# Scores through four PSUM banks, the maximum search through three single banks

## The chip, the cores and the metric

One Trainium2 chip, one program on its 8 cores. Every core computes the keys and values of all 4096 tokens and the output of its own 512 tokens, so the cores do the same work side by side. The metric is the device time of the slowest core, in microseconds (us).

## What is computed

One pre-norm layer on x of shape 4096 x 256 in fp32: attention with 16 heads of 16 dimensions over keys and values that a convolution of stride 2 halves to 2048, then a feed-forward layer with ternary weights.

```python
xn = layernorm(x)
q = xn @ q_w.T + q_b
xd = conv1d(xn, conv_w, stride=2, padding=1, per channel) + conv_b
k, v = xd @ k_w.T + k_b, xd @ v_w.T + v_b
att = softmax(einsum('bhnd,bhmd->bhnm', q, k) / 4)
x = x + einsum('bhnm,bhmd->bhnd', att, v) @ out_w.T + out_b
h = bitlinear(layernorm(x), w_fc) + gate * low_rank(layernorm(x))
x = x + bitlinear(relu(h) ** 2, w_proj)
```

The softmax subtracts the true maximum of each query row. This kernel finds it with a search of its own: all scores are computed once with less precise operands for their row maximum alone, and a second time in full, with the maximum subtracted inside the matmul.

## The kernel before

The order of the work is written out by hand for each engine, in five functions: `tensor` (TensorE), `vector` (VectorE, DVE), `scalar` (ScalarE, ACT), `gpsimd` (POOL) and `sync` (the DMA queue SP). Engines wait for one another on semaphores only.

**Steps.** The attention of a core is cut into 8 blocks of 256 queries and 4 heads, and each block into 8 steps of 256 keys, 64 steps in all. In a step TensorE does, in this order: four score matmuls of 256 columns (`score_pair(step, 0)`, L557; they fill two banks of 512 columns), one search unit (`max_scores`, L530), eight matmuls of probabilities by values of the step before (`times_v`, L575), and then the same three once more with `score_pair(step, 1)`. A stretch from one search unit to the next is called a half step below. ScalarE takes the exponential of each filled score bank (`exponentials`, L1183), two banks in a half step, and VectorE reduces each search unit (`reduce_max`, L878). The search runs ahead of the attention, 128 units in all: 20 of them before step 0, mixed into the key and value projections (L478, L486, L506) and transposes (L467), and then 2 in each of the steps 0 to 53. At a step's end stand smaller jobs by the tables `WEIGHT_STEPS` and `TAIL_STEPS`: transposed feed-forward weights (L605, L606, then `lower_w1`, L933, on VectorE), the division by the softmax sums, the output projection of the first 256 tokens, and, once per block, `combine_max` and `split_max` (L889 to L901) on VectorE.

**Search unit.** A unit is 128 queries by 512 keys for two heads: two matmuls (called halves here) that use different rows of the array and write the two banks of one PSUM tensor `wide`. There are two such tensors, used in turn. TensorE may start unit n once `s_max` says that unit n-2 is reduced, and VectorE reduces a unit with one instruction over 128 x 1024 elements that gives two maxima per row:

```python
if n >= 2:
    e.wait_ge(s_max, n - 1)
ins = e.matmul(wide[n % 2][:, half_rows * BANK:(half_rows + 1) * BANK], ...)
if j: ins.then_inc(s_unit, 1)
```

**Score banks.** All other PSUM results share single banks by `BankTable`, filled in while the program is built: `lend(key)` gives the bank that was lent longest ago, and the TensorE function `lend` then waits until that bank's former user is done (`s_exp` for a score bank, `s_emptied` or `s_direct` for others). Until step 54 the table has `RING_BANKS` = 0, 1, 3 for this. Bank 2 collects the sums of `times_v`. Banks 4 to 7, `LATE_BANKS`, belong to the search until step 54 and join the table then. In the opening, before the search begins, all eight are lent. So a score in an undisturbed half step waits for the exponential of the score three before it.

## Time and profile before

| | us |
|---|---|
| median of 3 runs | 355.08 (354.4 to 355.65) |
| the profiled execution, its own time | 355.12 |
| its span on the slowest core (core 6) | 353.5 |
| spans of the eight cores | 349.2 to 353.5 |

| engine | busy us | share |
|---|---|---|
| TensorE, matmuls | 310.3 | 88% |
| VectorE | 226.8 | 64% |
| ScalarE | 209.4 | 59% |
| GpSimd | 109.0 | 31% |

The span starts with the core's first instruction. Matmul ends are modelled, so TensorE shows as busy where short waits lie between matmuls; the starts of the matmuls tell more than the busy time. The run has three stages: the opening up to about 111 us (layer norm, convolution, projections, the first 20 search units), the steps with search from there to 292 us, and after it the last ten steps and the closing layers.

### The profile page before, as it was taken

How to read it: one execution, taken by the hardware profiler on the slowest of the kernel's cores; microseconds unless marked ns; L12 is line 12 of the kernel's file. 1: busy time of each engine (PE TensorE's matmuls, PEld its weight loads, DVE VectorE, ACT ScalarE, POOL GpSimd, SP SyncE). 2: the span in 40 equal slices, each digit the busy share in tenths (PEclk: the TensorE clock that was granted, in tenths of full speed). 3: DMA queues.
4: the chain of work that ended last, by engine and by line, in shares of the span. 5: the costliest groups of instructions: out<-in, count | busy, mean ns of one | idle time of the engine just before them, and what ended most of it. 6: DMA issues, size and time to landing. Idle time of an engine off the chain costs nothing.

```text
span 353.5 us, 7914 instructions; the slowest of 8 cores (349.2 to 353.5 us)
## 1 busy us (share of the span) xinstructions
PE 310.3 (88%) x2400; PEld 171.3 (48%) x2400; DVE 226.8 (64%) x375; ACT 209.4 (59%) x407; POOL 109.0 (31%) x115
## 2 busy tenths in 40 slices
PE   0578539799778999999999999999999999998995
PEld 0534413345324555455555555444446446546895
DVE  0689862677466548888778877878877882010235
ACT  0079843322125556877877776878786786884122
POOL 1134251200000002288666600581068323451000
PEclk9989958989889999999999999999999999999999
DMA  6950350028478811000000001000100000000000
GB/s 148 319 183 20 89 122 31 0 59 166 103 180 198 184 33 45 3 19 18 17 16 18 3 1 61 3 2 10 53 3 5 2 2 2 2 2 0 32 3 30
DMA packets 13211, 19.28 MB, mean 55 GB/s; under 512 B 1812, under 2 KB 6628, under 8 KB 13172
## 3 DMA queue, kind: packets, MB, share of 16 engines
q1 hardware_dynamic: 12592, 18.43, 20.2%
q8 instruction: 22, 0.36, 0.4%
q10 hardware_dynamic: 580, 0.35, 0.4%
q14 instruction: 17, 0.14, 0.2%
HBM read 14.05 MB, written 4.46 MB: 52 GB/s over the span
## 4 chain that ended last, share of the span: by engine, by line
PE 74%; DVE 9%; issue 5%; ACT 4%; POOL 3%; DMA 3%; ACTq 0%; DVEq 0%; POOLq 0%
PE bank L575 18%; PE bank L557 14%; PE wide L530 11%; PE bank L486 6%; PE bank L506 5%; PE bank L478 3%; DMA qw<-q_wT 3%; DVE stats L796 2%; PE wide L671 2%; PE bank L433 2%; PE bank L606 2%; PE bank L605 2%; PE bank L678 2%; PE wide L557 2%; DVE maxes L878 1%
## 5 line engine op out<-in xcount | busy, mean ns | idle before, releaser
L878 DVE TENSOR_REDUCE maxes<-wide 128x2 f32<-128x1024 f32 x128 | 154.0, 1223 | 28.1 <-PE wide L530 26.7
L1183 ACT ACTIVATE ring<-bank 128x512 f32<-128x512 f32 x231 | 125.5, 597 | 34.8 <-PE bank L557 34.3
L575 PE MATMUL bank<-ring,values 128*17 128x256 f32 x1024 | 79.9, 385 | 2.6 <-ACT ring L1183 1.7
L557 PE MATMUL bank<-queries,keys 50*128 50x256 f32 x462 | 65.8, 331 | 1.8 <-DVE k_split L829 0.9
L530 PE MATMUL wide<-keys,queries 48*128 48x512 f32 x256 | 60.3, 465 | 6.4 <-DVE xd L871 3.3
L557 PEld LDWEIGHTS bank<-queries,keys 50*128 50x128 f32 x462 | 41.1, 184 | 44.0 <-issue 41.6
L530 PEld LDWEIGHTS wide<-keys,queries 48*128 48x128 f32 x256 | 26.3, 186 | 21.6 <-issue 18.7
L575 PEld LDWEIGHTS bank<-ring,values 128*17 128x17 f32 x1024 | 17.4, 95 | 32.1 <-issue 29.9
L1356 POOL TENSOR_SCALAR prep<-prep,wstats 128x256 f32<-128x256 f32 (+1 forms) x12 | 13.7, 1141 | 57.4 <-DVE wstats L921 48.7
L486 PE MATMUL bank<-xd,kw 128*64 128x512 f32 (+1 forms) x32 | 20.8, 792 | 6.3 <-DVE xd L871 6.3
L433 PE MATMUL bank<-ident 128*128 128x128 f32 x86 | 12.2, 304 | 13.2 <-DMA qw<-q_wT 13.2
L1347 POOL TENSOR_TENSOR rstd<-meanvar,half 128x4 f32<-128x4 f32 (+1 forms) x11 | 10.7, 972 | 42.2 <-DVE meanvar L804 42.2
L1462 POOL TENSOR_TENSOR own<-own,ob_all 128x1024 f32<-128x1024 f32 x1 | 2.4, 2373 | 67.0 <-DVE ob_all L940 67.0
L433 PEld LDWEIGHTS bank<-ident 128*128 128x128 f32 x86 | 11.7, 218 | 13.3 <-issue 13.2
L1151 ACT ACTIVATE k_split<-bank,cols 64x512 fp32r<-64x512 f32 (+1 forms) x8 | 5.5, 685 | 19.3 <-PE bank L486 19.3
L478 PE MATMUL bank<-xd,spread 128*128 128x512 f32 x32 | 15.5, 624 | 1.3 <-POOL xd L1352 1.3
L506 PE MATMUL bank<-vw,xd 128*128 128x256 f32 x64 | 16.4, 401 | 0.1
L1183 ACT ACTIVATE ring<-wide 128x512 f32<-128x512 f32 x25 | 13.4, 602 | 4.8 <-PE wide L557 4.6
L1352 POOL TENSOR_TENSOR xd<-xd,tap 128x512 f32<-128x512 f32 x8 | 9.3, 1179 | 20.7 <-DVE xd L871 20.7
L1358 POOL TENSOR_SCALAR prep<-prep,wstats 128x256 f32<-128x256 f32 (+1 forms) x12 | 14.0, 1164 | 2.0 <-POOL prep L1356 2.0
L908 DVE RECIPROCAL rden<-sums 128x8 f32<-128x8 f32 x8 | 1.6, 197 | 20.0 <-ACT sums L1209 20.0
L829 DVE SCALAR_TENSOR_TENSOR k_split<-bank,cols,k_split 64x512 fp32r<-64x512 f32 (+1 forms) x8 | 5.9, 743 | 12.9 <-ACT k_split L1151 12.9
(150 smaller groups left out, 375.2 us busy)
## 6 DMA issues: line engine op xcount, KB each, us to landing
x_early<-x SPq DMA_DIRECT2D x4, 512.0 KB, 11.2
x_late<-x SPq DMA_DIRECT2D x4, 512.0 KB, 13.8
k_parts<-k_split SPq DMA_DIRECT2D x8, 256.0 KB, 3.7
keys<-k_parts SPq DMA_DIRECT2D x16, 128.0 KB, 4.1
keys<-k_parts SPq DMA_DIRECT2D x8, 256.0 KB, 4.9
k_parts<-k_split SPq DMA_DIRECT2D x8, 128.0 KB, 4.5
prep<-w_fc SPq DMA_DIRECT2D x8, 128.0 KB, 2.0
prep<-w_proj SPq DMA_DIRECT2D x2, 512.0 KB, 3.5
```

The costliest lines, as they stand in the source:

```text
L433: e.matmul(banks[PV_BANK][:, 0:P], ident[:, :], ident[:, :])
L478: ins = e.matmul(bank, spread[:, 1, k, hp, :], xd[:, s, k, :], start=(k == 0), stop=(k == KC - 1))
L486: ins = e.matmul(bank[0:end - first, :], kw[:, k, first:end], xd[:, s, k, :], start=(k == 0), stop=(k == KC - 1))
L506: ins = e.matmul(bank[:, j * C:(j + 1) * C], xd[:, s, k, kt * P:(kt + 1) * P], vw[:, k, :], start=(k == 0), stop=(k == KC - 1))
L530: ins = e.matmul(wide[n % 2][:, half_rows * BANK:(half_rows + 1) * BANK], queries[rows, q // QT, hp, q % QT * P:(q % QT + 1) * P], keys[ro ...
L557: ins = e.matmul(lent_banks[r][:, i * nq * P:(i + 1) * nq * P], keys[rows, hp, kt * P:(kt + 1) * P], queries[rows, q0 // QT, hp, :])
L575: ins = e.matmul(pv[32 * g:32 * g + VW, :], values[:, kt, BLOCKS[b][0] * G + g, :], probs[(G * step + g) % RING][:, i * CH:(i + 1) * CH], ...
L878: e.tensor_reduce(maxes[:, BLOCKS[b][0], q, 2 * gp:2 * gp + 2, at], wide[n % 2][:, :].rearrange("p (j n) -> p j n", j=2), AX_X, ALU.max) \
L1183: e.activation(probs[n % RING], banks[USE["s", n][0]], ACT.Exp).then_inc(s_exp, 1)
L1347: e.tensor_tensor(rstd[:, at], meanvar[:, at, 1], half[:, 0:n], ALU.pow).then_inc(s_rstd, 1)
L1356: e.tensor_scalar(t1, w, wstat[:, 1:2], None, ALU.is_gt).then_inc(s_tern, 1)
L1358: e.tensor_scalar(t2, w, wstat[:, 2:3], None, ALU.is_lt).then_inc(s_tern, 1)
```

## The change

Scores and all other lent results use four banks (0, 1, 3, 4) until step 54. The search uses the three banks 5, 6 and 7, one for each half: half u of the search (unit n has the halves 2n and 2n+1) writes bank 5 + u % 3 and counts `s_unit` by itself; VectorE reduces each half with its own instruction over 128 x 512 elements, and counts `s_max` each time. TensorE still waits once per unit, ahead of its first half: with u = 2n that wait is for `s_max` >= u - 1, that is, for the first half of unit n-1, whose bank the second half of unit n needs. The numbers of matmuls and of score columns stay as they are. VectorE has 256 reductions where it had 128. In the changed kernel L534 is the search matmul, L883 the reduction, and other lines lie one to five lines further down.

```diff
-        psum = [ctx.enter_context(nc.psum_tensor(f"bank{i}", [P, BANK], F32)) for i in range(4)]
-        wide = [ctx.enter_context(nc.psum_tensor(f"wide{i}", [P, 2 * BANK], F32)) for i in range(2)]
-        banks = [p[:, :] for p in psum] + [w[:, j * BANK:(j + 1) * BANK] for w in wide for j in range(2)]
+        psum = [ctx.enter_context(nc.psum_tensor(f"bank{i}", [P, BANK], F32)) for i in range(8)]
+        banks = [p[:, :] for p in psum]
...
-        RING_BANKS = (0, 1, 3)
-        LATE_BANKS = (4, 5, 6, 7)
+        RING_BANKS = (0, 1, 3, 4)
+        LATE_BANKS = (5, 6, 7)
...
+        SEARCH = len(LATE_BANKS)
...
-                    e.wait_ge(s_max, len(UNITS))
+                    e.wait_ge(s_max, 2 * len(UNITS))
...
-                        if n >= 2:
-                            e.wait_ge(s_max, n - 1)
+
+                        if u >= SEARCH:
+                            e.wait_ge(s_max, u - 1)
                         else:
-                            for key in search_after[2 * n:2 * n + 2]:
+                            for key in search_after[u:u + 2]:
                                 emptied(key)
+                            if u + 1 >= SEARCH:
+                                e.wait_ge(s_max, u - 1)
                     rows = slice(ROW_TILE * half_rows, ROW_TILE * half_rows + SPLIT)
-                    ins = e.matmul(wide[n % 2][:, half_rows * BANK:(half_rows + 1) * BANK],
-                                   queries[rows, q // QT, hp, q % QT * P:(q % QT + 1) * P], keys[rows, hp, at * SK:(at + 1) * SK])
-                    if j:
-                        ins.then_inc(s_unit, 1)
+                    e.matmul(banks[LATE_BANKS[u % SEARCH]],
+                             queries[rows, q // QT, hp, q % QT * P:(q % QT + 1) * P],
+                             keys[rows, hp, at * SK:(at + 1) * SK]).then_inc(s_unit, 1)
...
-                for n in range(first, end):
+                for u in range(2 * first, 2 * end):
+                    n, j = divmod(u, 2)
                     b, q, gp, at = UNITS[n]
-                    e.wait_ge(s_unit, n + 1)
-                    e.tensor_reduce(maxes[:, BLOCKS[b][0], q, 2 * gp:2 * gp + 2, at],
-                                    wide[n % 2][:, :].rearrange("p (j n) -> p j n", j=2), AX_X, ALU.max) \
-                        .then_inc(s_max, 1)
+                    head = 2 * gp + 1 - j
+                    e.wait_ge(s_unit, u + 1)
+                    e.tensor_reduce(maxes[:, BLOCKS[b][0], q, head:head + 1, at], banks[LATE_BANKS[u % SEARCH]],
+                                    AX_X, ALU.max).then_inc(s_max, 1)
...
-                e.wait_ge(s_max, last + 1)
+                e.wait_ge(s_max, 2 * (last + 1))
```

The instructions of TensorE, ScalarE, GpSimd and SP keep their order; what moves is which bank each uses, and so what it waits for. First, TensorE in the opening, at the first two search units (L530, now L534) and the key projection behind them (L486, now L487). Before:

```order
L530 MATMUL wide<-keys,queries 128x512 [waits s_direct,s_emptied4,s_emptied5]
L530 MATMUL wide<-keys,queries 128x512
L530 MATMUL wide<-keys,queries 128x512 [waits s_direct,s_emptied6,s_emptied7]
L530 MATMUL wide<-keys,queries 128x512
L486 MATMUL bank<-xd,kw 64x512 [waits s_emptied0]
L486 MATMUL bank<-xd,kw 64x512
```

Now:

```order
L534 MATMUL bank<-keys,queries 128x512 [waits s_direct,s_emptied5,s_emptied6]
L534 MATMUL bank<-keys,queries 128x512
L534 MATMUL bank<-keys,queries 128x512 [waits s_direct,s_emptied7,s_max]
L534 MATMUL bank<-keys,queries 128x512
L487 MATMUL bank<-xd,kw 64x512 [waits s_emptied2]
L487 MATMUL bank<-xd,kw 64x512
```

The second unit now waits for a reduction of the first (`s_max`), and the projection uses bank 2 in place of bank 0, which VectorE's `add_next_tap(2, 0)` empties.

Second, TensorE somewhat later, from the fifth search unit over a key projection (L486, now L487) to the sixth and seventh unit and the first values (L506, now L507). Before:

```order
L530 MATMUL wide<-keys,queries 128x512 [waits s_direct,s_max]
L530 MATMUL wide<-keys,queries 128x512
L486 MATMUL bank<-xd,kw 128x512 [waits s_emptied1]
L486 MATMUL bank<-xd,kw 128x512
L530 MATMUL wide<-keys,queries 128x512 [waits s_direct,s_max]
L530 MATMUL wide<-keys,queries 128x512
L530 MATMUL wide<-keys,queries 128x512 [waits s_direct,s_max]
L530 MATMUL wide<-keys,queries 128x512
L506 MATMUL bank<-vw,xd 128x256 [waits s_emptied3,s_const_v]
```

Now:

```order
L534 MATMUL bank<-keys,queries 128x512 [waits s_direct,s_max]
L534 MATMUL bank<-keys,queries 128x512
L487 MATMUL bank<-xd,kw 128x512 [waits s_direct]
L487 MATMUL bank<-xd,kw 128x512
L534 MATMUL bank<-keys,queries 128x512 [waits s_direct,s_max]
L534 MATMUL bank<-keys,queries 128x512
L534 MATMUL bank<-keys,queries 128x512 [waits s_direct,s_max]
L534 MATMUL bank<-keys,queries 128x512
L507 MATMUL bank<-vw,xd 128x256 [waits s_emptied2,s_const_v]
```

The projection waited for `add_next_tap(3, 0)` (bank 1) and now waits for an older user of bank 4, `split_direct_keys(2, 1)`; the wait for `s_max` has the same name in both, but another value.

Third, VectorE in steps 11 to 13, with a division (L908, L911), the scales and low parts of a weight (L917 to L933) and a combination (L889). Before:

```order
L878 TENSOR_REDUCE maxes<-wide 128x2 x4
L908 RECIPROCAL rden<-sums 128x8
L911 TENSOR_TENSOR attn<-sums,rden 128x2x64
L878 TENSOR_REDUCE maxes<-wide 128x2 x2
L917 TENSOR_SCALAR wstats<-wstats 128x1
L920 TENSOR_SCALAR wstats<-wstats 128x1
L921 TENSOR_SCALAR wstats<-wstats 128x1
L933 TENSOR_TENSOR w_lo<-w_whole,w_hi 128x2x128
L878 TENSOR_REDUCE maxes<-wide 128x2 x2
L889 TENSOR_REDUCE maxs<-maxes 128x8
```

Now:

```order
L883 TENSOR_REDUCE maxes<-bank 128x1 x8
L912 RECIPROCAL rden<-sums 128x8
L915 TENSOR_TENSOR attn<-sums,rden 128x2x64
L883 TENSOR_REDUCE maxes<-bank 128x1 x4
L921 TENSOR_SCALAR wstats<-wstats 128x1
L924 TENSOR_SCALAR wstats<-wstats 128x1
L925 TENSOR_SCALAR wstats<-wstats 128x1
L937 TENSOR_TENSOR w_lo<-w_whole,w_hi 128x2x128
L883 TENSOR_REDUCE maxes<-bank 128x1 x4
L893 TENSOR_REDUCE maxs<-maxes 128x8
```

Each reduction has become two; what stands between them has not moved.

## Rows read from the trace of the kernel before

**Rows 1.** The page: span, and the chain that ended last by line.

```profile
span 353.5 us, 7914 instructions; the slowest of 8 cores (349.2 to 353.5 us)
...
PE bank L575 18%; PE bank L557 14%; PE wide L530 11%; PE bank L486 6%; PE bank L506 5%; PE bank L478 3%; DMA qw<-q_wT 3%; DVE stats L796 2%; PE wide L671 2%; PE bank L433 2%; PE bank L606 2%; PE bank L605 2%; PE bank L678 2%; PE wide L557 2%; DVE maxes L878 1%
```

**Rows 2.** Busy time by stretch: us, length, each engine busy (instructions), PEclk, DMA.

```profile
69.40:72.80 3.40, 3.40 (x9) 1.49 (x8) 1.41 (x2) 0.69 (x1) 1.01 (x1) 0.50 0.06 14
...
111.40:291.80 180.40, 178.18 (x1627) 93.27 (x1626) 142.00 (x183) 134.09 (x273) 75.33 (x74) 1.00 0.12 29
```

**Rows 3.** Timeline, steps without side jobs: start us, duration, engine, line, operation, count.

```profile
246.22 0.51 PE L530 MATMUL wide<-keys,queries 48*128 48x512 f32 x2
...
251.24 2.50 DVE L878 TENSOR_REDUCE maxes<-wide 128x2 f32<-128x1024 f32 x2 [0.23 <-PE wide L530]
...
251.96 0.45 PE L530 MATMUL wide<-keys,queries 48*128 48x512 f32 x2
252.27 1.09 ACT L1183 ACTIVATE ring<-bank 128x512 f32<-128x512 f32 x2 [0.36 <-PE bank L557]
252.33 0.63 PE L575 MATMUL bank<-ring,values 128*17 128x256 f32 x8
252.89 0.59 PE L557 MATMUL bank<-queries,keys 50*128 50x256 f32 x4
253.39 0.51 PE L530 MATMUL wide<-keys,queries 48*128 48x512 f32 x2
...
254.00 2.46 DVE L878 TENSOR_REDUCE maxes<-wide 128x2 f32<-128x1024 f32 x2 [0.27 <-PE wide L530]
254.38 0.50 PE L557 MATMUL bank<-queries,keys 50*128 50x256 f32 x4
254.72 0.40 PE L530 MATMUL wide<-keys,queries 48*128 48x512 f32 x2
```

**Rows 4.** Timeline, the last units ahead of step 0.

```profile
98.99 0.73 PE L530 MATMUL wide<-keys,queries 48*128 48x512 f32 x4
...
99.60 1.23 DVE L878 TENSOR_REDUCE maxes<-wide 128x2 f32<-128x1024 f32 x1 [0.83 <-PE wide L530]
100.75 0.74 DVE L829 SCALAR_TENSOR_TENSOR k_split<-bank,cols,k_split 128x512 fp32r<-128x512 f32 x1
100.98 0.50 PE L530 MATMUL wide<-keys,queries 48*128 48x512 f32 x2 [1.25 <-DVE maxes L878]
101.40 2.35 DVE L878 TENSOR_REDUCE maxes<-wide 128x2 f32<-128x1024 f32 x2
102.77 0.51 PE L530 MATMUL wide<-keys,queries 48*128 48x512 f32 x2 [1.29 <-DVE maxes L878]
```

**Rows 5.** Instructions that write the tile maxes: duration ns min/median/max.

```profile
L878 DVE TENSOR_REDUCE maxes<-wide x128: 1205/1226/1229, 49.1 to 292.4; 128x2 f32<-128x1024 f32 x128
L889 DVE TENSOR_REDUCE maxs<-maxes x8: 185/186/190, 92.5 to 293.8; 128x8 f32<-128x32 f32 x8
```

**Rows 6.** Timeline, the half step behind one of the eight weight jobs.

```profile
188.83 0.39 PE L530 MATMUL wide<-keys,queries 48*128 48x512 f32 x2
...
189.40 0.58 DVE L933 TENSOR_TENSOR w_lo<-w_whole,w_hi 128x256 fp32r<-128x256 f32 x1 [0.34 <-ACT w_whole L1226]
...
189.90 1.21 DVE L878 TENSOR_REDUCE maxes<-wide 128x2 f32<-128x1024 f32 x1
190.44 0.50 PE L530 MATMUL wide<-keys,queries 48*128 48x512 f32 x2
```

**Rows 7.** Timeline, VectorE around the combination of block 1.

```profile
131.03 2.45 DVE L878 TENSOR_REDUCE maxes<-wide 128x2 f32<-128x1024 f32 x2 [2.32 <-PE wide L530]
...
134.33 2.36 DVE L878 TENSOR_REDUCE maxes<-wide 128x2 f32<-128x1024 f32 x2
```

**Rows 8.** Timeline, VectorE's division of one block.

```profile
152.69 0.20 DVE L908 RECIPROCAL rden<-sums 128x8 f32<-128x8 f32 x1
152.99 0.29 DVE L911 TENSOR_TENSOR attn<-sums,rden 128x128 f32<-128x128 f32 x1
153.20 2.35 DVE L878 TENSOR_REDUCE maxes<-wide 128x2 f32<-128x1024 f32 x2
```

**Rows 9.** Timeline, the half steps at the output projection of the first tokens.

```profile
274.65 0.39 PE L530 MATMUL wide<-keys,queries 48*128 48x512 f32 x2
...
276.67 3.49 DVE L878 TENSOR_REDUCE maxes<-wide 128x2 f32<-128x1024 f32 x3
```

**Rows 10.** Timeline, TensorE at the key projection ahead of the sixth search unit.

```profile
68.10 2.46 PE L486 MATMUL bank<-xd,kw 128*128 128x512 f32 x4 [2.14 <-DVE xd L871]
```

## The prediction

> **What bounds the kernel now.** I read the chain of waits first [rows 1]: nearly all of it is TensorE, and the three lines of a half step (L575, L557, L530) lead it; reductions hardly appear. The busy times by stretch [rows 2] then show the steps with search, 180.4 us of the span: VectorE is busy for 142.0 of them, ScalarE for 134.1, and TensorE shows as all busy at the full granted clock. Busy time cannot say more, so I read starts of matmuls in a stretch without side jobs [rows 3]. From 246.22 to 254.72 lie six half steps, 1.42 us each. That is also the mean of all 79 half steps of this stage that hold nothing but the three lines; the other 28 hold a side job of TensorE. The half step from 253.39 to 254.72 takes 1.33 (0.99 to the next scores, 0.34 from there to the unit), with no wait in it that I can find. The one before it, 251.96 to 253.39, takes 1.43: the four score matmuls start at 252.89, and the search unit comes 0.50 later where 0.34 is enough (254.38 to 254.72). The two exponentials run from 252.27 to 253.36, so the first ends at about 252.86, and the second score bank of this half step is the one that it empties. This is the wait that a fourth ring bank takes away. VectorE waits in each of these steps for TensorE (0.23 and 0.27), so it is not the bound here, but it is close: back to back its reductions start 1.13 apart (two in 2.35, one lasts 1.22) [rows 4, 5].
>
> **What becomes of the search's wait.** This decides the forecast. Before, unit n waits for the reduction of unit n-2; two units can be under way. Now it waits for the first half of unit n-1, and its round trip is:
> - matmul start to start of the reduction: 98.99 to 99.60 [rows 4], 0.60. Both halves of a unit run side by side on the array (two matmuls in 0.50), so the first half is not ready earlier.
> - the reduction of 128 x 512. No row shows it. A reduction of 1024 elements lasts 1.226, one of 32 lasts 0.186 [rows 5]: 1.05 ns an element, and 0.69 for 512. The ends: 0.57, half of the 1.13 from one full reduction to the next, as if an instruction cost nothing of itself; and 0.74, the two-input instruction on 512 elements [rows 4]. I take 0.69, since it is the same operation.
> - its end to the next unit's start: 99.60 + 1.23 = 100.83 to 100.98, 0.15; again at 102.77 [rows 4].
>
> Together 1.44, of which I take 1.43 as the sums of rounded numbers run high (ends 1.32 and 1.49). A half step without waits takes 1.33 [rows 3], so the new wait ends last in it. The ring's wait is then gone, with or without the fourth bank, because ScalarE needs 1.09 of 1.43.
>
> **The sum, steps with search.**
> - 79 plain half steps: 79 x (1.43 - 1.42) = +1. The gain of the ring and the loss in the search cancel here.
> - VectorE's other work used to hide in the depth of two units. Undisturbed, the second half now ends 0.60 + 0.59 + 0.69 = 1.88 (0.59 is 0.69 less the 0.10 by which full reductions overlap) after a unit's start and the next unit is ready at 2.03; whatever VectorE inserts beyond 0.15 delays the next unit, and TensorE with it, all of it, as units follow each other through this wait.
> - Eight weight jobs [rows 6]: L933 waits for ScalarE and TensorE and ends at 189.98; the unit of 188.83 is long ready. Its first half is reduced from 189.90 to 190.59, and the next unit starts at 190.74, 1.91 after the last, in place of 1.43: 8 x 0.48 = +3.8.
> - Seven combinations [rows 7]: the reduction ahead ends at 133.48, the next begins at 134.33, 0.85. The next but one unit then comes at 1.88 + 0.85 + 0.69 + 0.15 = 3.57 instead of 2 x 1.43: +0.71. That holds for three of them (steps 5, 13, 29); in two (37, 45) side matmuls of some 0.6 leave 0.2 of it; one falls on a weight job and one on the search's end. +2.5.
> - Five divisions clear of a weight job [rows 8]: from 152.69 to 153.20, 0.4 to 0.5 beyond the reductions, 0.3 each: +1.5.
> - The output projection [rows 9]: VectorE comes back at 276.67; 276.67 + 0.69 + 0.15 = 277.51 for a unit that followed 274.65 by 2.86 and would by 1.43: +1.4.
> - Three chains of scales (steps 9, 31, 42), six or three tiny instructions that wait for ScalarE. They are part of the 10 to 20 us of VectorE's other work (142.0 busy [rows 2], less 108 reductions of 1.226 or 1.13 [rows 4, 5]); I put 0.8 on each, an estimate between 0 and 1.5: +2.5.
>
> That is +13 in all; bounds +5 (with 1.33, below which the natural length counts, 79 x 0.10 = 8 less) and +18 (with 1.49, 79 x 0.06 = 5 more).
>
> **The opening.** Five times units stand next to each other on TensorE. Before, they start within 0.34 and 0.73 covers four matmuls [rows 4]; now 1.43 apart, +1.2 for each of four places between 62 and 86 us, and +1.1 for the last four units ahead of step 0, where 98.99 to 102.77 becomes 4.9. Against it stand waits that other banks take away: the projection at 68.10 idles 2.14 for VectorE's tap [rows 10], the one behind the first two units about 0.7 for another (0.74 for an instruction of that kind [rows 4]), and the clock, which stood at half for the 3.4 us behind that idle time [rows 2] and cost up to 1.7, may hold. 4.8 + 1.1 - 2.1 - 0.7 - 1.7 = +1.4; bounds -1.5 and +6 (no clock regained). Behind step 54 nothing changes: both kernels wait there for the last reduction, and the ring then has seven banks in both.
>
> Sum: +13 + 1.4 = +14.4. The profiled execution took 355.12, the median is 355.08, so **369.5 us**, 4% slower. VectorE gets 128 more instructions; a half starts 0.59 after the other where a pair took 1.13, some +0.05 each pair. That alone costs nothing, as VectorE has 1.43 for 1.18.
>
> The Trainium skill, page "VectorE: DVE Perf Modes", section on the TRN2 errata, gives a PSUM read 120 cycles on top of one per element at 0.96 GHz. By that a half would take 0.66 and 1024 elements 1.19, where the trace has 1.226; the turnaround would be 1.40 and the sum some 3 us lower.
>
> **Rivals.**
> - *The finer cut pays off (faster).* In the steps with search the score waits vanish and the first half, reduced early, lets the next unit in on time. For it: the ring wait is real [rows 3], and VectorE had idle time. It needs a turnaround of 1.24 or less, that is a half reduced in 0.49, below the 0.53 that 1.05 ns an element takes without any fixed part. All 79 half steps would then take 1.24 at best (252.33 less 251.96, 0.56 and 0.34 make 1.27 where nothing waits): 79 x 0.18 = -14, **341 us**. It decides below 1.33, where the search's wait stops to bind. Chance 0.07. "Perfetto Trace Analysis", section "Optimizing Scalar/DVE Operations", in the Trainium skill has the rule for it: where such an engine isn't saturated but leaves bubbles on others, smaller instructions let work finish sooner. In this trace the bubble is not behind the reductions but behind the exponentials.
> - *A draw.* A half's reduction frees its bank after 0.58, the turnaround is 1.33, plain half steps gain 8 less 1 and the side jobs and the opening take it back: **356 us**. Against it: both waits in rows 4 begin only after the full 1.23. Chance 0.08, half of it within 0.3% (which a measurement of this kernel can hardly tell from no change).
> - *Side jobs stay hidden.* TensorE's own side jobs give VectorE back its lag, and only the opening and a third of those terms remain: **362 us**. Chance 0.18.
> - *Longer turnaround and a colder opening.* A half takes 0.74, the turnaround is 1.48, +5 in the steps, and the longer idle times of TensorE ahead of step 0 bring another 3.4 us at half clock, +1.7: **376 us**. Chance 0.15.
> - The forecast: 0.52, its own range 365 to 373.
>
> Faster 0.09, same 0.04, slower 0.87. The range 359 to 377 leaves out the first two rivals and the far edge of the last.
>
> **What would show it.** Right: L883 with a median near 0.69 us; L534 at 1.43 us apart in plain steps, with idle time of TensorE ahead of it put down to VectorE's maxes, tens of times where there were three; no wait for an exponential between the score matmuls; 1.9 behind weight jobs; step 0 some 1 to 2 us later; the last 60 us unchanged. Wrong: plain half steps of 1.33 or less, or reductions under 0.6, would point to the first two rivals; if the difference lay before 111 us, the turnaround would not be the cause.

## The result, and the profile after

The changed kernel takes 381.37 us (median of 4 runs, 379.5 to 383.73), the kernel before 354.82 beside it: a ratio of 1.0726, 95% interval 1.0659 to 1.0793. It is 7.3% slower. The forecast was 369.5 with a range up to 377, so the sign was right and the size was not: the result is 4 us above the range. In some executions, of any kernel, one die runs at a lower granted clock and takes longer; the ratio here rests on the other two of the four (381.87 and 379.5), and of e1 below only one such execution is left, so it has no ratio.

The page of the changed kernel: span, granted clock in 40 slices, chain of waits by line, and the groups of the reduction and of the search matmul (busy us and mean ns, then idle time before them and what ended most of it).

```profile
span 380.2 us, 8170 instructions; the slowest of 8 cores (369.1 to 380.2 us)
...
PEclk9988969999979999999995675999999889999999
...
PE bank L578 16%; PE bank L534 12%; PE bank L560 11%; DVE maxes L883 7%; PE bank L487 4%; PE bank L507 4%; PE bank L674 3%; DMA qw<-q_wT 3%; PE bank L479 3%; DVE stats L799 2%; PE bank L609 2%; PE bank L608 2%; PE bank L434 2%; PE bank L681 2%; ACT ring L1187 1%
...
L883 DVE TENSOR_REDUCE maxes<-bank 128x1 f32<-128x512 f32 x256 | 164.8, 685 | 40.3 <-PE bank L534 33.2
...
L534 PE MATMUL bank<-keys,queries 48*128 48x512 f32 x256 | 64.8, 494 | 26.7 <-DVE maxes L883 23.3
```

Two things have changed against [rows 1]. The reduction has gone from 1% to 7% of the chain, and TensorE now sits idle for 26.7 us ahead of search matmuls (6.4 before), 23.3 of them put down to L883. And the clock row has a hole near its middle (5, 6, 7, 5): TensorE runs at a lower clock in the steps.

Where the time lies is read from busy time by stretch on the slowest core, core 3 (columns as in [rows 2]), cut at the starts of units 22 and 127, and from two stretches within the steps.

```profile
0.00:113.80 113.80, 75.62 (x257) 38.24 (x257) 72.36 (x184) 43.96 (x73) 19.93 (x27) 0.91 0.48 121
113.80:318.50 204.70, 192.82 (x1627) 93.64 (x1626) 150.18 (x288) 134.19 (x273) 75.28 (x74) 0.90 0.10 24
318.50:380.20 61.70, 54.58 (x519) 39.97 (x517) 14.67 (x32) 31.01 (x61) 13.74 (x14) 0.99 0.03 10
...
198.50:215.60 17.10, 17.10 (x103) 7.57 (x102) 9.11 (x18) 8.38 (x20) 8.45 (x11) 0.50 0.01 2
...
222.40:239.50 17.10, 17.06 (x102) 7.67 (x102) 9.96 (x20) 7.82 (x16) 0.00 (x0) 0.50 0.10 32
```

The same stretch of the steps on core 7, the fastest:

```profile
114.40:307.50 193.10, 180.11 (x1629) 88.58 (x1628) 149.73 (x288) 133.88 (x273) 75.58 (x74) 0.98 0.11 26
```

And on core 3 of the kernel before:

```profile
107.70:289.60 181.90, 179.51 (x1627) 93.40 (x1626) 142.07 (x183) 134.07 (x273) 75.42 (x74) 0.99 0.13 30
```

Core 3 went from 351.6 to 380.2: opening 107.7 to 113.8 (+6.1), steps 181.9 to 204.7 (+22.8), rest 62.0 to 61.7. Over the eight cores the mean of the opening went from 108.4 to 113.5 (+5.1). But the slowest core of before was core 6, whose opening was 111.4 long: from slowest core to slowest core, which is the metric, the opening gives +2.4 and the steps +24.3. The two kernels issue the same matmuls in the steps, yet core 3 of the changed one needs 11.6 us more for them than core 7. The difference is time at a granted clock of 0.50, that is 1.2 GHz instead of 2.4. Per core:

| core | steps, us | of it at half clock | steps less 0.34 x that |
|---|---|---|---|
| 0 | 197.1 | 17.1 | 191.3 |
| 1 | 193.1 | 6.8 | 190.8 |
| 2 | 202.6 | 35.4 | 190.6 |
| 3 | 204.7 | 41.0 | 190.8 |
| 4 | 201.1 | 34.4 | 189.4 |
| 5 | 202.5 | 35.4 | 190.5 |
| 6 | 197.0 | 17.1 | 191.2 |
| 7 | 193.1 | 6.8 | 190.8 |
| before, all but core 3 | 180.4 to 180.6 | 0 | 180.5 |

The 0.34 comes from the rows: a plain half step takes 1.41 us at full clock (below) and 2.14 at half, so a microsecond at half clock does the work of 0.66. With it the eight cores agree on 189.4 to 191.3, most on about 190.8. The steps thus lost 10.3 us at full clock, for which the forecast had 13, and the clock took another 14 on the slowest core, for which it had nothing.

The full-clock part, core 7. Plain half steps:

```profile
148.46 0.49 PE L534 MATMUL bank<-keys,queries 48*128 48x512 f32 x2
...
149.86 0.50 PE L534 MATMUL bank<-keys,queries 48*128 48x512 f32 x2
...
151.28 0.51 PE L534 MATMUL bank<-keys,queries 48*128 48x512 f32 x2
```

1.40 and 1.42 apart; most plain half steps of this core read 1.41. Behind a weight job:

```profile
181.67 0.39 PE L534 MATMUL bank<-keys,queries 48*128 48x512 f32 x2
...
182.24 0.43 DVE L937 TENSOR_TENSOR w_lo<-w_whole,w_hi 128x256 fp32r<-128x256 f32 x1 [1.28 <-ACT w_whole L1230]
182.60 1.27 DVE L883 TENSOR_REDUCE maxes<-bank 128x1 f32<-128x512 f32 x2
...
183.42 0.49 PE L534 MATMUL bank<-keys,queries 48*128 48x512 f32 x2 [0.37 <-DVE maxes L883]
```

Behind a combination:

```profile
226.37 0.49 PE L534 MATMUL bank<-keys,queries 48*128 48x512 f32 x2
...
227.00 0.18 DVE L893 TENSOR_REDUCE maxs<-maxes 128x8 f32<-128x32 f32 x1 [0.17 <-DVE maxes L883]
...
227.67 1.29 DVE L883 TENSOR_REDUCE maxes<-bank 128x1 f32<-128x512 f32 x2
...
228.51 0.50 PE L534 MATMUL bank<-keys,queries 48*128 48x512 f32 x2 [0.65 <-DVE maxes L883]
```

At the output projection:

```profile
289.15 0.39 PE L534 MATMUL bank<-keys,queries 48*128 48x512 f32 x2
...
291.16 1.29 DVE L883 TENSOR_REDUCE maxes<-bank 128x1 f32<-128x512 f32 x2
...
292.00 0.50 PE L534 MATMUL bank<-keys,queries 48*128 48x512 f32 x2 [1.47 <-DVE maxes L883]
```

In each the chain is the same: VectorE does something else, the first reduction starts late, and the next unit starts 0.82 to 0.84 behind the start of that reduction (182.60 to 183.42, 227.67 to 228.51, 291.16 to 292.00), the reduction's 0.68 and its 0.14 to 0.16 of signal.

Now the clock. Core 3, TensorE, around the start of the first long stretch at half clock, and the unit at which the second begins:

```profile
197.29 0.51 PE L560 MATMUL bank<-queries,keys 50*128 50x256 f32 x4
198.35 0.65 PE L534 MATMUL bank<-keys,queries 48*128 48x512 f32 x2 [0.55 <-DVE maxes L883]
198.93 1.05 PE L578 MATMUL bank<-ring,values 128*17 128x256 f32 x8
...
222.44 0.80 PE L534 MATMUL bank<-keys,queries 48*128 48x512 f32 x2 [0.36 <-DVE maxes L883]
```

The unit at 198.35 has waited 0.55 for the reduction behind a weight job, and the eight matmuls behind it take 1.05 where they take 0.63 at full clock. The second long stretch, from 222.40, begins in the same way, at a unit that waited 0.36 behind a weight job. In it a plain half step takes 2.13 or 2.14, and nothing waits for VectorE: TensorE is its own bound there, 17.06 to 17.10 of the 17.10 us busy. So the slower clock hides the search's wait and costs more than it. In the steps of this core 22 search units and one score matmul wait, 0.2 to 1.5 us each and 11.8 us in sum.

### The profile page after: what moved, and what is told of

It reads as the page before. It is cut to its first block, busy times and chain, and to the rows that moved or that the text cites. A ratio compares the mean times of both kernels' runs of the same rounds, so it can differ in the third digit from the quotient of the medians.

```text
span 380.2 us, 8170 instructions; the slowest of 8 cores (369.1 to 380.2 us)
## 1 busy us (share of the span) xinstructions
PE 323.0 (85%) x2400; PEld 171.8 (45%) x2400; DVE 237.2 (62%) x503; ACT 209.2 (55%) x407; POOL 109.0 (29%) x115
## 4 chain that ended last, share of the span: by engine, by line
PE 67%; DVE 14%; issue 9%; ACT 4%; DMA 3%; POOL 1%; DVEq 1%; ACTq 0%; POOLq 0%
PE bank L578 16%; PE bank L534 12%; PE bank L560 11%; DVE maxes L883 7%; PE bank L487 4%; PE bank L507 4%; PE bank L674 3%; DMA qw<-q_wT 3%; PE bank L479 3%; DVE stats L799 2%; PE bank L609 2%; PE bank L608 2%; PE bank L434 2%; PE bank L681 2%; ACT ring L1187 1%
## 5 line engine op out<-in xcount | busy, mean ns | idle before, releaser
L883 DVE TENSOR_REDUCE maxes<-bank 128x1 f32<-128x512 f32 x256 | 164.8, 685 | 40.3 <-PE bank L534 33.2
L1187 ACT ACTIVATE ring<-bank 128x512 f32<-128x512 f32 x256 | 138.1, 597 | 54.4 <-PE bank L560 51.3
L578 PE MATMUL bank<-ring,values 128*17 128x256 f32 x1024 | 86.9, 415 | 2.5 <-ACT ring L1187 1.7
L534 PE MATMUL bank<-keys,queries 48*128 48x512 f32 x256 | 64.8, 494 | 26.7 <-DVE maxes L883 23.3
L560 PE MATMUL bank<-queries,keys 50*128 50x256 f32 x512 | 69.2, 350 | 0.8 <-ACT ring L1187 0.8
L560 PEld LDWEIGHTS bank<-queries,keys 50*128 50x128 f32 x512 | 42.3, 201 | 51.4 <-issue 49.6
L534 PEld LDWEIGHTS bank<-keys,queries 48*128 48x128 f32 x256 | 28.5, 202 | 47.1 <-issue 42.3
L1360 POOL TENSOR_SCALAR prep<-prep,wstats 128x256 f32<-128x256 f32 (+1 forms) x12 | 13.7, 1141 | 74.4 <-DVE wstats L925 73.5
L487 PE MATMUL bank<-xd,kw 128*64 128x512 f32 (+1 forms) x32 | 19.2, 736 | 0.0
L479 PE MATMUL bank<-xd,spread 128*128 128x512 f32 x32 | 16.5, 662 | 2.4 <-POOL xd L1356 2.4
L507 PE MATMUL bank<-vw,xd 128*128 128x256 f32 x64 | 16.0, 392 | 0.0
L1122 ACT ACTIVATE picked<-bank,picked_bias,cols 128x512 fp32r<-128x512 f32 x10 | 7.8, 776 | 12.7 <-PE bank L479 7.8
```

Source lines behind the costliest of these rows:

```text
L479: ins = e.matmul(bank, spread[:, 1, k, hp, :], xd[:, s, k, :], start=(k == 0), stop=(k == KC - 1))
L487: ins = e.matmul(bank[0:end - first, :], kw[:, k, first:end], xd[:, s, k, :], start=(k == 0), stop=(k == KC - 1))
L507: ins = e.matmul(bank[:, j * C:(j + 1) * C], xd[:, s, k, kt * P:(kt + 1) * P], vw[:, k, :], start=(k == 0), stop=(k == KC - 1))
L534: e.matmul(banks[LATE_BANKS[u % SEARCH]], queries[rows, q // QT, hp, q % QT * P:(q % QT + 1) * P], keys[rows, hp, at * SK:(at + 1) * SK]). ...
L560: ins = e.matmul(lent_banks[r][:, i * nq * P:(i + 1) * nq * P], keys[rows, hp, kt * P:(kt + 1) * P], queries[rows, q0 // QT, hp, :])
L578: ins = e.matmul(pv[32 * g:32 * g + VW, :], values[:, kt, BLOCKS[b][0] * G + g, :], probs[(G * step + g) % RING][:, i * CH:(i + 1) * CH], ...
```

## The experiments

Each is compared with the kernel before on the same chip. Under "steps" the stretch from the start of unit 22 to that of unit 127 is meant, under "opening" what lies ahead of it. A plain half step has no side job of TensorE; an undisturbed one has none of VectorE either.

**e1: the fourth ring bank taken away, search as in the change.** Bank 4 stands idle from the start of the steps to step 54.

```diff
-        RING_BANKS = (0, 1, 3, 4)
+        RING_BANKS = (0, 1, 3)
+        SPARE = (4,)
```

> The search as in the change (three single banks, halves), the scores back on three ring banks; bank 4 stays unused from the opening to step 54. Theory A (the round trip of the search, matmul to half a reduction to the next unit, 1.41 us in the changed kernel, sets the half step, and the fourth ring bank is then worth nothing): the time of the changed kernel within 1%, 378 to 385 us, plain half steps 1.41. Rival B (the loss comes from the lent banks, whose places all moved): back towards 355 by more than half. Rival C (the fourth ring bank does earn something beside the loss): slower than the changed kernel by over 1.5%, 387 or more.

Measured: 388.59 us. The profiled execution was a longer one, 399.75 us: steps from 193.5 (3.4 at half clock) to 219.3 (81.9 at half clock), 191.5 to 193.0 by the reckoning of the table above; opening 116.5 to 119.6. Undisturbed half steps at full clock take 1.41 on cores 1 and 7, as in the changed kernel. What follows: a plain half step is as long with three ring banks as with four, so the change's wait is not one of the ring, and rival B falls. The fourth bank is worth 1 to 1.5 us in the steps at full clock, and the opening of this execution is some 5 longer, with 23.9 to 30.7 us of it at half clock for 20.2 to 23.9 in the changed kernel, so not all of the 5 need be the bank's. That is less than the search loses with its fourth. The number of theory A was missed because it left that out, and rival C had the size.

**e2: the kernel before with its reductions halved.** Ring of three, search of four single banks; unit n waits for both halves of unit n-2 in effect.

```diff
-        wide = [ctx.enter_context(nc.psum_tensor(f"wide{i}", [P, 2 * BANK], F32)) for i in range(2)]
...
+                            e.wait_ge(s_max, u - 2)
...
-                for n in range(first, end):
+                for u in range(2 * first, 2 * end):
```

> Three ring banks and four search banks as before the change, but each half reduced by its own instruction; TensorE waits for both halves of unit n-2. Theory A (depth, not the number of instructions): 355 to 358 us, plain half steps 1.40 to 1.43, no stretch of half clock in the steps. Rival D (the doubled number of VectorE instructions costs, through its 0.05 us a pair or more): 362 us or more. Rival C has nothing to say here.

Measured: 355.53 us, ratio 1.0017 (0.9976 to 1.0058), steps 180.5 to 180.6 with no half clock on any core. The 128 further instructions of VectorE cost nothing that shows within that interval. The rule that smaller instructions let work finish sooner (the Trainium skill, "Perfetto Trace Analysis", section "Optimizing Scalar/DVE Operations") gains nothing here either: with two units of depth TensorE hardly waited for the reductions (3.0 us in the kernel before, all of it ahead of step 0).

**e3: the change with the reduction's time cut.** Each reduction reads 256 of its 512 columns.

```diff
-                    e.tensor_reduce(maxes[:, BLOCKS[b][0], q, head:head + 1, at], banks[LATE_BANKS[u % SEARCH]],
+                    e.tensor_reduce(maxes[:, BLOCKS[b][0], q, head:head + 1, at], banks[LATE_BANKS[u % SEARCH]][:, 0:BANK // 2],
```

> The changed kernel with each reduction over the first 256 of its 512 columns, so the maxima leave out half of the keys of each tile; all else is as in the changed kernel. A half's reduction then takes about 0.42 and the round trip 0.6 + 0.42 + 0.15 = 1.17 us, under the natural 1.33. Theory A: plain half steps of 1.25 to 1.35, the granted clock holds through the steps, 345 to 356 us. Rival B or any cause that does not run through the reduction's length: no less than 370.

Measured: 352.86 us, ratio 0.9928 (0.9888 to 0.9967); steps 176.8 to 181.1. A reduction takes 416 ns (median), and undisturbed half steps at full clock fall to 1.22, some to 1.32, core 7:

```profile
L883 DVE TENSOR_REDUCE maxes<-bank x256: 406/416/427, 47.9 to 286.3; 128x1 f32<-128x256 f32 x128
```

```profile
149.16 0.39 PE L534 MATMUL bank<-keys,queries 48*128 48x512 f32 x2
...
149.65 0.76 DVE L883 TENSOR_REDUCE maxes<-bank 128x1 f32<-128x256 f32 x2
...
150.37 0.40 PE L534 MATMUL bank<-keys,queries 48*128 48x512 f32 x2
```

A reduction shorter by 0.27 us makes the kernel 28.5 us faster (381.4 to 352.9). The way through the reduction is the cause, and the clock's loss hangs on it: it shrinks to at most 13.7 us of half clock on a core. The cut also relieves VectorE apart from this wait, but e4 shows that this alone is worth 6 us, nearly all in the opening.

**e4: the same cut in the kernel before**, to tell what the ring is worth.

> The kernel before with each reduction over the first 256 columns of both banks (half of the keys of each tile are left out of the maxima); it stands beside the changed kernel with short reductions and shows what the fourth ring bank is worth where the search binds in neither. If the score ring's own round trip (scores, exponential, next scores) sets its half step: plain half steps still 1.39 to 1.42, 351 to 355 us, and the changed kernel with short reductions faster by 5 to 10 us. If the ring's waits are worth nothing: both within 2 us.

```diff
-                                    wide[n % 2][:, :].rearrange("p (j n) -> p j n", j=2), AX_X, ALU.max) \
+                                    wide[n % 2][:, :].rearrange("p (j n) -> p j n", j=2)[:, :, 0:BANK // 2], AX_X, ALU.max) \
```

Measured: 348.75 us, ratio 0.9814 (0.9731 to 0.9898). The steps take 180.0 on six cores and 181.4 on two, and undisturbed half steps are what they were before the change, 1.33 and 1.39 by turns (core 3: units at 189.41, 190.74, 192.13, 193.47), although VectorE has far less to do. So VectorE does not set them. Set beside e3, where most take 1.22, the ring of four saves some 0.14 in such a half step; over all 79 plain ones that would be 11 us, but the whole stage gains only 3 on six cores (176.8 to 177.0) and nothing on core 0 (181.1): some of e3's half steps take 1.32, with one unit of depth VectorE's side work still delays units (1.48 to 1.59 behind weight jobs in e3), and 3.4 to 13.7 us of half clock are left. e3's opening is longer, too (107 to 112 against 102.8 to 104.9). In all e3 is slower than e4. The advantage that was expected of e3 did not come.

**e5: the change, with useless matmuls of TensorE before units that waited.** 48 in all by the table (the expectation said 46), none in the opening; each writes the bank that the unit then overwrites.

```diff
+        FILLERS = {25: 1, 33: 3, 41: 3, 45: 1, 47: 2, 49: 3, 51: 1, 57: 1, 61: 1, 65: 2, 69: 1, 75: 1, 77: 1, 79: 1, 81: 3, 84: 2, 85: 1, 92: 1, 93: 1, 97: 1, 100: 2, 107: 5, 108: 2, 113: 1, 117: 6, 125: 1}
...
+                        if n in FILLERS:
+                            e.wait_ge(s_max, u - 2)
+                            for _ in range(FILLERS[n]):
+                                e.matmul(banks[LATE_BANKS[u % SEARCH]][:, 0:P], ident[:, :], ident[:, :])
```

> The changed kernel with 46 matmuls of 128 x 128 without use (into the search bank that the next half overwrites) ahead of those search units in the steps that came over 1.59 us after the last one, 1 to 6 of them where TensorE stands idle for VectorE. Theory A (the idle time of TensorE lets the granted clock fall in the steps, and that is what the forecast of 369.5 left out): no or hardly any half clock between units 22 and 127, that stage near 191 us on every core, the time of the slowest core 367 to 372, so added work makes the kernel faster. Rival E (the long half steps are long for another reason and the low clock only follows): 381 or more, as 46 matmuls of 0.22 us come on top.

Measured: 371.88 us, ratio 1.0519 (1.0493 to 1.0545), 9.5 us faster than the change. The steps take 195.1 to 195.3 on all cores, with 1.2 us at half clock on core 0 and none on the others. Core 0, the stage, then a filler (L530, two records for each) ahead of its unit (L539):

```profile
112.40:307.50 195.10, 192.95 (x1723) 100.15 (x1722) 150.68 (x288) 133.92 (x273) 75.58 (x74) 1.00 0.10 24
```

```profile
197.09 0.71 PE L530 MATMUL bank<-ident 128*128 128x128 f32 x4
197.73 0.50 PE L539 MATMUL bank<-keys,queries 48*128 48x512 f32 x2
```

The units wait as before, only that the wait is filled; the work grew and the time fell. That shows the clock's share apart from that of the waits. What the fillers cost, 195.1 against 190.8, is that some end later than the wait that they fill: the half steps behind units 83 and 99 take 2.64 and 2.68 where they took 1.94 and 1.93.

**e6: the same with 32 more in the opening.**

Against e5, with e5's table called `steps` here:

```diff
+        FILLERS = {3: 5, 6: 5, 9: 5, 13: 5, 17: 5, 18: 4, 19: 3, **steps}
```

> As the run with fillers in the steps, and 32 more in the opening, ahead of units 3, 6, 9, 13 and 17 to 19, which wait 1.4 us for the unit before them. Theory A: the opening ends 2 to 4 us earlier than in the changed kernel (about 110 in place of 113), the time 364 to 369. Rival E: no earlier.

Measured: 371.51 us, ratio 1.0513 (1.0485 to 1.0542). The opening takes 110.7 to 112.8 in place of 111.4 to 114.2: about 1 us, where more was expected. The fillers took little of the half clock in units 0 to 20 away (10.0 us on the mean core for 11.6 in e5) and these units gained nothing; from unit 20 to unit 22 half clock fell from 3.9 to 0.5 and the time from 6.8 to 5.3. So in step 0 the clock is worth some 1.5 us, and what it is worth ahead of it this run does not show.

**e7: the change up to unit 19, the banks of before from there on.**

```diff
+        def search_bank(u):
+            return 5 + u % 3 if u < 40 else 4 + u % 4
...
-        table.banks = list(RING_BANKS)
+        table.banks = [0, 1, 3]
```

> The opening as in the change (search on banks 5 to 7, bank 4 lent), the steps as before it (three ring banks, search on 4 to 7 with both halves of unit n-2 awaited; each half still reduced on its own). Theory A: the steps take 180 to 182 us with no half clock, the opening ends near 113 as in the changed kernel, and the time is 356 to 361. A rival, that the opening's state carries over into the steps: steps over 185.

Measured: 356.39 us (eight of ten runs 354.84 to 359.61, the other two 373.66 and 379.5), ratio 1.0027 (0.999 to 1.0064); opening 109.2 to 111.9 (mean 110.9, 2.4 more than before the change), steps 180.5 to 180.7 on seven cores, 181.8 on one. The state of the opening does not carry over into the steps.

**e8: the reverse, the old search of four banks up to unit 19, the change from there on.**

```diff
+        def search_bank(u):
+            return 4 + u % 4 if u < 40 else 5 + u % 3
```

> The other way round: the opening as before (search on banks 4 to 7, three lent), the steps as in the change. Theory A: the opening ends near 109, the steps take 193 to 205 with 7 to 41 us of half clock on one core or another, 373 to 382 us in all. Together with the run above the two parts add up to the change: about 4 and 22 us.

Measured: 381.9 us (377.58 to 387.42), ratio 1.075 (1.066 to 1.0839); steps 193.1 to 198.7 in the profiled execution, 190.1 to 191.3 by the reckoning of the table. Its opening ended at 112.0 to 117.3 where 109 was expected: from unit 20 to 22, where the search of three begins, it took 5.7 for 4.3, and 22.5 to 34.1 us ahead of unit 22 were at half clock, for 17.1 to 23.9 before the change; what brought these was not tried. So the two runs do not add up to the microsecond, but with e7 nearly the whole loss arises from unit 20 on.

**e9: the next unit waits for the whole last unit.**

```diff
-                            e.wait_ge(s_max, u - 1)
+                            e.wait_ge(s_max, u)
```

> The changed kernel, but TensorE waits for both halves of unit n-1, so only one unit is under way. Theory A by the same sum: round trip 0.60 + 0.59 + 0.68 + 0.13 = 2.0 us, plain half steps of 2.0 where the changed kernel has 1.41, with half clock in most of the steps; 79 x 0.59 = 47 us and the clock's part on top: 430 to 450 us. If waits at this point were cheap, under 400.

Measured: 470.4 us, a single run, 20 above the upper end expected. Core 0:

```profile
118.70:398.00 279.30, 265.87 (x1627) 123.68 (x1627) 152.78 (x288) 135.82 (x273) 75.18 (x74) 0.60 0.06 17
```

```profile
201.29 0.79 PE L534 MATMUL bank<-keys,queries 48*128 48x512 f32 x2
202.15 1.29 DVE L883 TENSOR_REDUCE maxes<-bank 128x1 f32<-128x512 f32 x2 [1.01 <-PE bank L534]
203.59 0.79 PE L534 MATMUL bank<-keys,queries 48*128 48x512 f32 x2
```

The half step is 2.30: 0.86 to the reduction's start, 1.29 for both halves, 0.15 back, with 221 us of the stage at half clock. Here wait and clock feed each other: the unit's matmuls take 0.79 for 0.50, and the reduction starts later for it.

**e10: ring of three, search of four single banks, search and score matmuls woven.** In plain places the search matmul of one half goes between the two score matmuls of the other row group.

```diff
+            def scores_and_unit(step, gp, first):
...
+                for r in range(2):
+                    rows = slice(ROW_TILE * r, ROW_TILE * r + SPLIT + HALVES)
+                    bank = lend(("s", step * G + 2 * gp + r))[1]
+                    for i in range(KEY_TILES[b]):
...
+                        ins = e.matmul(bank[:, i * nq * P:(i + 1) * nq * P],
+                                       keys[rows, hp, kt * P:(kt + 1) * P], queries[rows, q0 // QT, hp, :])
...
+                        if i == 0:
+                            u = first + r
...
+                            e.wait_ge(s_max, u + 1 - SEARCH)
+                            at_rows = slice(ROW_TILE * (1 - r), ROW_TILE * (1 - r) + SPLIT)
+                            e.matmul(banks[LATE_BANKS[u % SEARCH]],
+                                     queries[at_rows, sq // QT, shp, sq % QT * P:(sq % QT + 1) * P],
+                                     keys[at_rows, shp, sat * SK:(sat + 1) * SK]).then_inc(s_unit, 1)
```

> The banks of before (three for scores, four for the search, each half reduced on its own), but in the steps each half of the search is issued between the two score matmuls of the other half of the array's rows, and waits by itself. The second score bank is then filled some 0.4 us later, after the exponential that it waits for. If the round trip of the score ring (1.40 us from scores to the exponential to the next scores) sets the half step before the change: plain half steps 1.22 to 1.35 and 345 to 352 us. If not, or if matmuls of the two row halves no longer run side by side in this order: 355 or more.

Measured: 351.52 us (10 runs), ratio 0.9929 (0.9896 to 0.9962): 0.7% faster than the kernel before, with an interval that leaves out 1. Steps 177.4 to 178.1. On core 2 (L596 search, L582 scores, L613 probabilities by values):

```profile
197.93 0.38 PE L582 MATMUL bank<-queries,keys 50*128 50x256 f32 x1
197.94 0.52 PE L596 MATMUL bank<-keys,queries 48*128 48x512 f32 x1
...
198.66 0.63 PE L613 MATMUL bank<-ring,values 128*17 128x256 f32 x8
199.21 0.38 PE L582 MATMUL bank<-queries,keys 50*128 50x256 f32 x1
199.22 0.49 PE L596 MATMUL bank<-keys,queries 48*128 48x512 f32 x1
```

Score and search matmuls start together, on different rows of the array, and the half step is 1.28 here, 1.21 to 1.30 in most plain places.

**e11: the same weaving with the change's banks.**

```diff
-        RING_BANKS = (0, 1, 3)
-        LATE_BANKS = (4, 5, 6, 7)
+        RING_BANKS = (0, 1, 3, 4)
+        LATE_BANKS = (5, 6, 7)
```

> The banks of the changed kernel in the same woven order. Each half then waits for the reduction three halves back and no longer for the one two back that a unit's common wait asks for; at 1.25 us a half step the second half has 0.2 us to spare. Theory A (the common wait of a unit's two halves is the cause): most of the loss goes, 350 to 362 us. Rival: three search banks are too few in any order, 370 or more.

Measured: 381.04 us, ratio 1.0761 (1.0719 to 1.0803). Plain half steps are 1.22 to 1.23 here too, since each half waits for its own bank; but behind weight jobs they are 1.8 and at other side jobs 2 to 2.9. Steps from 188.9 (10.2 at half clock) to 206.7 (63.3). The waits of core 2, who waited for whom, us, times, and the longest:

```profile
PE bank L534 <- DVE maxes L926: 10.6, 8, 3.5
...
PE bank L596 <- DVE maxes L926: 10.6, 18, 1.5
```

This felled a theory of mine, that the one common wait ahead of both halves is the cause. The plain half step no longer has it, and the kernel is as slow. By the reckoning of the table its steps take 185.0 to 186.5 and those of e10 175.7 to 176.4, so three search banks cost 9 to 10 us at full clock with weaving and 10.3 without; the weaving itself saves 4 to 5 in both, which more half clock takes back here. What three banks lack is slack for VectorE's side work.

## Why the prediction was right in sign and wrong in size

- **What bounds the kernel before.** TensorE, as predicted. But the half step without any wait is not 1.33: e3, with four ring banks and short reductions, runs at 1.22 in most undisturbed ones, and e10 at about 1.25.
- **Plain half steps.** The forecast took 1.42 for the kernel before, and found that ring and search cancel. The six of [rows 3] hold a first one of 1.68; between the rows shown there stand, on core 6:

```profile
247.90 0.50 PE L530 MATMUL wide<-keys,queries 48*128 48x512 f32 x2
...
249.23 0.44 PE L530 MATMUL wide<-keys,queries 48*128 48x512 f32 x2
...
250.62 0.51 PE L530 MATMUL wide<-keys,queries 48*128 48x512 f32 x2
```

Undisturbed half steps took 1.33 and 1.39 by turns, 1.36 in the mean, and the 1.42 over all 79 comes from those with a side job of VectorE (1.50 in the mean on core 7), which the forecast priced once more, and a few that wait for something else (1.67 to 1.96). At 1.41 the search's wait thus costs 0.05 in each; ring and search nearly cancel, and not quite. That was partly luck: the round trip was right and the length of before too high.
- **The wait's round trip.** Forecast 0.60 + 0.69 + 0.15, rounded to 1.43. The reduction takes 0.682 (median on core 3), and the half step 1.41. By an estimate from the figures of the page "VectorE: DVE Perf Modes" of the Trainium skill, section on the TRN2 errata, a half would take 0.66 and the turnaround 1.40; the trace lies between.
- **Side jobs of VectorE at full clock.** Weight jobs take 1.74 or 1.75 in six places and 1.93 to 1.95 in two, where 1.91 was forecast for all: [rows 6] shows an L933 of 0.58, and six of the eight took 0.42 to 0.45 before the change too. The first reduction starts 0.93 behind the unit (181.67 to 182.60) and not 1.07. Combinations 2.13 to 2.23 where VectorE's work is not hidden, +0.72 to +0.82 (forecast +0.71). Division 1.70 to 1.72, +0.3 (0.3). Output projection 2.85 (2.86). The three chains of scales 2.24, 1.72 and 2.64, +2.4 in sum over 1.41 (2.5).
- **Their sum.** +10.3 for the steps at full clock against +13. Core 7 of both kernels, half step by half step, without the four that touch half clock: undisturbed ones +2.8 in 53 (forecast +1), weight jobs +2.3 (+3.8), combinations +3.0 (+2.5), divisions +1.2 (+1.5), scales +0.9 (+2.5, but before the change they already took 1.94, 1.63 and 2.15), output projection +1.4 (+1.4), the half step behind unit 22 +1.1 and those with side jobs of TensorE -2.8 (neither in the forecast). So the near agreement rests in part on errors of both signs.
- **The step that failed: the clock in the steps.** The prediction had the granted clock in the opening alone, and in no term of the steps. There, behind idle times of 0.2 to 1.5 us, most of which its own terms price, it fell to 0.50 for 6.8 to 41.0 us, with 0.34 us lost in each: 2 us on the best core, 14 on the slowest, which is what the metric sees. e5 shows it by the opposite way: the clock held with the waits filled, and 9.5 us gained. Of the rivals, the one with the colder opening (376) was nearest, but its two mechanisms, a turnaround of 1.48 and another 3.4 us at half clock ahead of step 0, are not what happened: half clock ahead of unit 20 was 18.8 us on the mean core and is 17.0.
- **The term that was mis-sized: the opening.** +1.4 was forecast; measured are +6.1 on core 3 and +5.1 in the mean of the cores. Of the 5.1, 1.4 lie ahead of the first search unit (44.9 to 46.4), which need not be the change's: e4, alike to the kernel before up to there, has 46.0. From unit 0 to unit 20 it is +1.2 (59.1 to 60.3), about what the five places and the waits taken away were to give. The other 2.5 lie between units 20 and 22, in step 0, which the list of five places left out. In the kernel before, core 7:

```profile
103.22 0.50 PE L530 MATMUL wide<-keys,queries 48*128 48x512 f32 x2
...
103.80 0.39 PE L530 MATMUL wide<-keys,queries 48*128 48x512 f32 x2
...
104.17 0.74 DVE L829 SCALAR_TENSOR_TENSOR k_split<-bank,cols,k_split 64x512 fp32r<-64x512 f32 x1 [3.12 <-ACT k_split L1151]
```

and in the changed kernel, core 7:

```profile
107.75 0.50 PE L534 MATMUL bank<-keys,queries 48*128 48x512 f32 x2
...
108.70 0.74 DVE L832 SCALAR_TENSOR_TENSOR k_split<-bank,cols,k_split 64x512 fp32r<-64x512 f32 x1 [3.25 <-ACT k_split L1155]
109.37 2.68 DVE L883 TENSOR_REDUCE maxes<-bank 128x1 f32<-128x512 f32 x4
110.19 0.50 PE L534 MATMUL bank<-keys,queries 48*128 48x512 f32 x2 [1.70 <-DVE maxes L883]
```

Unit 21 stood 0.58 behind unit 20 and now stands 2.44 behind it, as the reduction of unit 20 is queued on VectorE behind `k_split`, which waits for ScalarE. The other 0.5 comes behind unit 21, where the four matmuls of the key projection take 3.47 (at 111.02) where they took 1.98. They run at half clock, core 7:

```profile
111.00:114.50 3.50, 3.50 (x8) 1.25 (x6) 1.05 (x2) 1.08 (x2) 0.00 (x0) 0.56 1.08 157
```

All eight cores spend 3.2 to 7.3 us at half clock between units 20 and 22, where the kernel before spends 0 to 1.3; in e6 six of the eight spend none there, and on these the way from unit 21 to 22 takes 2.59 in place of 4.1 to 4.9. Here too the clock was left out of the forecast.
- **Behind step 54** nothing was to change: 61.6 to 62.1 us on all cores, before and after.
- **Signs named for "right".** Reductions near 0.69, idle time put down to `maxes` tens of times (30 on core 3 where it was 3), no wait for an exponential between score matmuls in undisturbed half steps, an unchanged end: these came. Units stand 1.41 apart and not 1.43, behind weight jobs mostly 1.74 and not 1.9, and unit 20 comes 2.6 us later where 1 to 2 were named. None of the signs spoke of the clock in the steps, so they could not warn of what failed.

Of what is left open: why one core of the same program spends 6.8 us at half clock and another 41.0. Nothing in the order of work differs between them. It is not a property of the core: in the four runs of the changed kernel core 5 has a mean granted clock of 0.922, 0.936, 0.949 and 0.963. Nor does the length of a wait decide: behind the same chain of scales unit 107 waits 1.25 on core 7, where a fall follows (270.52), and 1.26 on core 3, where none does (280.73). No run here separates it.

## What to carry to other kernels

When PSUM banks are moved between two users, price each user's round trip and, apart from it, the slack that it leaves for everything else queued on the engine that empties the banks: in the plain loop the two uses nearly cancelled here, at the side jobs they did not. Short waits on TensorE cost more than their length where the granted clock falls behind them (14 us on the slowest core here), and different amounts on each core, so sum them for the slowest core, at both clock levels. A cheap probe is to fill the waits with useless matmuls: if the kernel gets faster, the clock is part of the loss.

## What the runs showed of the hardware

- The granted clock fell although none of TensorE's waits in the steps was longer than 1.5 us: the first long fall on core 3 stands behind waits of 0.36 (190.60) and 0.55 us (198.35), and in the whole stage 192.82 of 204.70 us show as busy. The kernel before has no half clock in its steps on seven of eight cores. "TensorE: Matmul & The Clock Gate" in the Trainium skill, section "A second HAM failure mode: psum-queue depth-cycling", tells of short idle times between groups of matmuls that cycle through PSUM banks and let the clock swing between its two levels; the trace agrees, at 0.50 and 1.00.
- A kernel with 4% more matmul records (2496 for 2400) ran 2.5% faster (371.88 for 381.37), with half clock gone from its steps on seven cores and down to 1.2 us on one (e5).
- A reduction from PSUM takes 0.682 us for 512 elements, 0.416 for 256 and 1.226 for 1024 [rows 5]; two of 512 in a row take 1.27 to 1.29, so they overlap by some 0.08.
